# TensorE's program as one straight line: two loops of the Mamba-2 kernel unrolled

### Which function is being tuned?

```python
proj = layernorm(x) @ in_proj_w.T
gate, hBC, dt = split(proj)                  # 8192, 8192 + 2*8*128, 128 columns
hBC = silu(conv4(hBC) + conv_b)              # causal, 4 taps per channel
hs, B, C = split(hBC)                        # 128 heads of 64; 8 groups of B and C
dt = softplus(dt + dt_bias); A_dt = -exp(A_log) * dt
# per head, in 8 chunks of 128 tokens:
Y_diag = ((C @ B.T) * exp(segsum(A_dt))) @ (hs * dt)
Y_off = (C @ previous_state) * exp(cumsum(A_dt))
xg = (Y_diag + Y_off + D * hs) * silu(gate)
normed = xg * rsqrt(mean(xg * xg over each of 8 norm groups) + eps) * norm_weight
x = x + layernorm(normed @ out_proj_w.T)
x = x + layernorm((silu(z @ W_gate.T) * (z @ W_up.T)) @ W_down.T)   # z = layernorm(x)
```

### What does the change do?

TensorE's two loops become loops of the Python program that writes the kernel. Each group is then written out once, its waits compare with constants, and there is no branch back. The other engines keep their loops.

```diff
@@ prologue, block.tensor
-                with pe.Fori(3, G) as g:
+                for g in range(3, G):
                     group(g)
@@ heads, block.tensor
                 norm_group(0, True)
-                with pe.Fori(1, G) as J:
+                for J in range(1, G):
                     norm_group(J, False)
```

### What did one profiled run look like?

The page is one execution under the profiler, slowest core; times in us unless marked ns, Lnnn a source line. Parts: engine busy times, 40 slices in busy tenths (PEclk is TensorE's granted clock), DMA queues, the critical chain, the costliest instruction groups (busy, mean ns, idle before and its releaser), DMA issues. The chain is left out here.

```text
span 2050.8 us, 30966 instructions
## 1 busy us (share of the span) xinstructions
PE 1936.5 (94%) x10944; PEld 1539.9 (75%) x10944; DVE 1514.5 (74%) x1771; ACT 1128.3 (55%) x1456; POOL 530.4 (26%) x372
## 2 busy tenths in 40 slices
PE   6899999999999999999999999999999999978997
PEld 5687777777777777777777777777777777756886
DVE  7767787678768976797678858885879587974236
ACT  4445566556655665566457646664676467632133
POOL 1332260225012601351135113510341034200001
PEclk9999999999999999999999999999999999989999
DMA  3464323342224232332333333333323332411122
GB/s 99 128 170 139 131 88 94 95 144 88 91 91 135 94 98 95 117 107 93 100 109 105 107 100 109 105 101 101 113 87 115 105 113 84 150 56 42 50 63 93
DMA packets 101735, 210.59 MB, mean 103 GB/s; under 512 B 14512, under 2 KB 40752, under 8 KB 101616
## 3 DMA queue, kind: packets, MB, share of 16 engines
q1 hardware_dynamic: 99104, 204.32, 31.2%
q0 software_dynamic: 2512, 4.46, 0.7%
HBM read 191.70 MB, written 17.04 MB: 102 GB/s over the span
## 5 line engine op out<-in xcount | busy, mean ns | idle before, releaser
L58 PE MATMUL psum<-xT_hi,w_hi 128*128 128x512 f32 x1336 | 541.8, 406 | 23.6 <-DVE w_lo L988 9.2
L59 PE MATMUL psum<-xT_lo,w_hi 128*128 128x512 f32 x1336 | 522.8, 391 | 0.0
L60 PE MATMUL psum<-xT_hi,w_lo 128*128 128x512 f32 x1336 | 522.1, 391 | 0.0
L1304 POOL TENSOR_TENSOR hsc<-hb,cpar 128x1024 f32<-128x1024 f32 x64 | 137.3, 2145 | 891.6 <-ACT hb L1081 891.6
L1184 DVE SCALAR_TENSOR_TENSOR hb<-psum,cpar,hb 128x1023 f32<-128x1023 f32 x189 | 242.2, 1282 | 140.2 <-ACT hb L1062 135.6
L58 PEld LDWEIGHTS psum<-xT_hi,w_hi 128*128 128x128 f32 x1336 | 251.1, 188 | 105.2 <-issue 36.6
L60 PEld LDWEIGHTS psum<-xT_hi,w_lo 128*128 128x128 f32 x1336 | 251.1, 188 | 54.9
L59 PEld LDWEIGHTS psum<-xT_lo,w_hi 128*128 128x128 f32 x1336 | 251.5, 188 | 46.7
L1155 DVE TENSOR_TENSOR m_t<-m_t,bcg 128x1024 f32<-128x1024 f32 x128 | 206.9, 1617 | 15.2 <-ACT m_t L1016 14.4
L1011 ACT ACTIVATE psum<-psum 128x1024 f32<-128x1024 f32 x128 | 129.5, 1012 | 160.7 <-PE psum L1351 160.7
L66 PE MATMUL psum<-w_hi,g_hi 128*128 128x512 f32 x512 | 205.5, 401 | 3.8 <-DVE g_lo L1239 3.2
(11 more groups left out here) (143 smaller groups left out, 3141.1 us busy)
## 6 DMA issues: line engine op xcount, KB each, us to landing
bcg<-bcg_scratch SPq DMA_DIRECT2D x128, 768.0 KB, 4.4
w_raw<-w_main SPq DMA_DIRECT2D x256, 256.0 KB, 2.6
w_raw<-w_ffn SPq DMA_DIRECT2D x22, 256.0 KB, 2.6
w_raw<-w_down SPq DMA_DIRECT2D x22, 256.0 KB, 2.6
w_raw<-w_bcdt SPq DMA_DIRECT2D x17, 256.0 KB, 2.9
bcg_scratch<-hb SPq DMA_DIRECT2D x8, 512.0 KB, 3.2
bcg_scratch<-pb_st SPq DMA_DIRECT2D x8, 512.0 KB, 3.4
bcg_scratch<-pg_st SPq DMA_DIRECT2D x8, 512.0 KB, 4.6
```

Of the source, the lines that this page charges most:

```text
L58: pe.matmul(out, w_hi[:, w], x_hi[:, kc, cols], start=(kc == 0), stop=False)
L59: pe.matmul(out, w_hi[:, w], x_lo[:, kc, cols], start=False, stop=False)
L60: last = pe.matmul(out, w_lo[:, w], x_hi[:, kc, cols], start=False, stop=(kc == KC - 1))
L1304: pool.tensor_tensor(hsc[:, 4 * q + i, :], hb[i % 2][:, :], cpar[:, 4 * q + i, TAPS + 1:TAPS + 2].to_broadcast([P, L]), ALU.mult).then_inc ...
```

### How long did it take before?

| | before |
|---|---|
| time of the profiled execution | 2052.61 us |
| its span | 2050.8 us |
| TensorE matmuls busy | 1936.5 us (94%), 10944 instructions |
| TensorE weight loads busy | 1539.9 us (75%) |
| VectorE / ScalarE / GpSimd busy | 1514.5 / 1128.3 / 530.4 us |
| granted TensorE clock, mean | 0.99 |
| DMA, instruction queue q8 | 101 packets, 1.65 MB, 0.3% of 16 engines |

### Did it help?

Run time stayed within half a per cent, down by 0.33%.

| | before | after |
|---|---|---|
| median time | 2051.23 us (20 runs, 2049.07 to 2053.04) | 2043.78 us (20 runs, 2042.52 to 2050.13) |
| time after / before | | 0.9967, 95% interval 0.9960 to 0.9974 |
| span of the profiled execution | 2050.8 us | 2043.8 us |
| TensorE matmuls busy | 1936.5 us | 1935.0 us |
| packets of the instruction queue q8 | 101 | 88 |

What follows compares the result with a forecast made beforehand. TensorE was taken to bound the heads, its matmuls busy 94% of the span. From 2051.25 us, 7.25 us came off (6.2 to 7.5 for six seams, up to 1 for the prologue), giving 2044.0 us, range 2039.5 to 2050.0 us.

Steps and rivals of the forecast that it cites:

- The six waits for issue are the branches, worth 6.2 to 7.5 us: At the heads' group seams: six branches back leave TensorE idle 6.2 us; by start times up to 1.25 us each.
- Waits on register values cost nothing inside a pass: Inside the heads' groups: constant waits in group 0 and register waits in group 7 take the same 11.41 us.
- The gain would be kept, since the next wait for VectorE hangs on the moved tile: In the heads, 12 us after a seam: the wait for w_lo moves forward with the first tile, keeping the gain.
- Straight code of eight groups might be fetched late: Strongest way to slower: 14 gaps of 1.08 us, one per half group, giving 2060 us; chance of slower 0.07.
- The prologue's four branches lie under waits for other engines, and unrolling them is worth up to 1 us: In the prologue's loop: its four branches show no issue waits of their own; up to 1 us added for them.

### Why was the prediction right?

The main cause is the branch back over a whole norm group in TensorE's program. Each of the six took TensorE's sequencer 3.8 to 4.0 us; matmuls issued ahead covered 2.7 to 2.8 us of that, and the rest left TensorE idle, 1.3 to 1.6 us from the start of a group's last matmul to the first of the next, where straight code takes 0.23 us. Measured to the group's third tile the six seams gave back 78.83 - 71.63 = 7.20 us, and the kernel went from 2051.23 to 2043.78 us, 7.45 us less. The forecast was 2044.0 us. That it came within 0.3 us is in part luck: it took 7.25 us off, from 6.2 to 7.5 us for the heads and up to 1 us for the prologue, and the prologue's share was nothing while the heads gave nearly the top of their range.

- *The six waits for issue are the branches, worth 6.2 to 7.5 us.* Right. With two groups to a pass, so that only two branches stayed, the kernel took 2046.96 us, and just those two seams showed waits for issue, of 1.05 and 1.06 us. The start times were a better measure than the 6.2 us of idle time that the waits name: the six seams took 8.50 us from start to start, and 8.50 - 6 x 0.23 = 7.1 us. Matmuls overlap, so idle time begins only when the last one ends.
- *Waits on register values cost nothing inside a pass.* Right, and at a seam too: in that same run the seams inside a pass had register waits and no branch, and took 0.23 us. With each group in a loop of a single pass, which keeps the counting and the comparison, the time was 2043.13 us.
- *The gain would be kept, since the next wait for VectorE hangs on the moved tile.* Right: that wait was 0.55 us and became 0.64 us, so 0.09 us a seam went back.
- *Straight code of eight groups might be fetched late.* It wasn't. In the trace after the change no matmul waits for issue at all.
- *The prologue's four branches lie under waits for other engines, and unrolling them is worth up to 1 us.* This step failed. Unrolling the prologue's loop alone gave 2051.46 us against 2051.24 us, nothing; but not because a wait for another engine hides a branch as dear as the heads'. The prologue's four branches last 0.21 to 0.24 us where the heads' last 3.8 to 4.0 us, and at a prologue seam two matmuls start 0.23 us apart with the branch between them. What sets the cost is how far back the branch goes: over two instructions, or over a pass of 72 or 96 matmuls, it took 0.21 to 0.24 us and left no gap, the 96 in a stretch where TensorE is busy from end to end; over some 1,180 matmuls (one group) or twice that, it took 3.8 to 4.0 us and left a gap of about 1.2 us.

The traces also show what the far branch waits for. Four kernels have nineteen far branches in all: the kernel before and the one with the prologue alone unrolled six each, the one with two groups to a pass two, and one in which the heads' branch was moved by two tiles five. Within each of them exactly one packet of 16 KB starts in the instruction queue, and the branch ends 1.35 to 1.52 us after that packet, whether the packet starts 1.3 us or 4.2 us after the branch. Within none of the thirteen short branches does one start. So a far branch waits until a piece of the program has been read.

That also explains the moved branch. It was put where TensorE waits 0.8 us in any case, and the kernel took 2058.99 us; each of the five seams was 1.81 us longer than in straight code. The wait was over 1.5 to 2.0 us before the branch ended and added nothing to it. The branch itself lasted 6.1 to 6.6 us, because its packet started 3.7 to 4.3 us after it and not 1.3 to 1.7. Why the packet started late is argued, not shown: for the first 3.3 us of these branches the 16 DMA engines were 0.96 to 0.97 busy, in the kernel before 0.56 to 0.82 over the first 1.5 us, and a read that has to stand behind that traffic would start late. No run kept those engines quiet there.

### What carries over to other kernels?

Look in TensorE's timeline at each place where a loop's pass ends, and compare the start-to-start time with the pace of the rows around it; a wait for issue there, once a pass, is what shows of a branch back, and the count of such waits times that gap is about what unrolling can give. Then look at the rows of the loop's own line: they give the whole length of the branch, of which only what outlasts the matmuls issued ahead of it shows. A short loop may have no gap, and then unrolling it brings nothing. A wait beside the branch covers it only as long as the branch doesn't grow there: at the one place tried it grew by over 2 us, so look at its length again after moving it, or take it away.

### What did the runs show of the hardware?

A branch back over a whole group of some 1,180 matmuls held TensorE's sequencer for 3.8 to 4.0 us here, and for 6.1 to 6.6 us at a place with busy DMA engines; one over 96 matmuls held it for 0.21 to 0.24 us. About 1.2 us of the first showed as idle time, because the sequencer was 2.7 to 2.8 us ahead of the matmuls. Where between 96 and 1,180 matmuls the long branch begins wasn't measured.

The granted clock of TensorE falls after short pauses, but not after every one. Once a group TensorE waits 1.7 us for VectorE's state. Stretches of 2 us of the kernel before, in group 1 (the first two lines) and group 2 (the last two):

```profile
500.00:502.00 2.00, 0.90 (x16) 0.66 (x12) 2.00 (x3) 1.91 (x3) 0.73 (x1) 1.00 0.13 18
...
504.00:506.00 2.00, 2.00 (x11) 1.77 (x10) 2.00 (x4) 0.00 (x0) 0.00 (x0) 0.50 0.22 92
```

```profile
710.00:712.00 2.00, 0.32 (x5) 0.21 (x2) 2.00 (x4) 1.51 (x2) 0.20 (x1) 1.00 0.44 92
712.00:714.00 2.00, 2.00 (x17) 1.76 (x17) 2.00 (x3) 0.00 (x0) 0.93 (x2) 1.00 0.74 289
```

The pauses themselves, in group 1 and group 2:

```profile
502.58 1.69 PE L1412 MATMUL psum<-bcg,state 128*128 128x128 f32 x8 [1.68 <-DVE state L1210]
...
711.82 1.13 PE L1412 MATMUL psum<-bcg,state 128*128 128x128 f32 x8 [1.68 <-DVE state L1210]
```

After the same pause of 1.68 us the clock fell from 1.00 to 0.50, from 2.4 to 1.2 GHz, in group 1 and stayed at full in group 2. The Trainium skill says in "TensorE: Matmul & The Clock Gate", in its part 1 on the clock gate, that the clock is passed whole or by half according to how busy the engine has lately been; the trace agrees that a pause comes first, and shows that the same pause may or may not bring the fall; what decides it these rows don't show. A group with such a dip is 1.3 to 1.6 us longer: of the kernel before, groups 1 and 3 took 207.85 and 209.00 us, the first without a branch and the second with one, and groups 2 and 4 took 207.62 and 207.68 us with one. After the change groups without a dip took 206.3 us and those with one 207.75 to 207.92 us. Which groups dip differs from trace to trace, and so do the times of single executions, by some microseconds.
